# Last stage of a fused transformer block: the residual added by an identity product, statistics read from PSUM, and block 0's k and r from scaled weights

## The chip, the cores and the metric

The kernel runs on one core of one Trainium2 chip. The metric is device time in microseconds; of several runs the median counts. All five engines of the core work from their own queues, in the order in which the program issues to them, and wait for one another by semaphores: TensorE (PE, matrix products, results in PSUM), VectorE (DVE), ScalarE (ACT), GpSimd (POOL) and SyncE (SP, which issues DMAs).

## What is computed

Four residual steps over 2048 tokens of 128 channels: softmax attention, a feed-forward (ffn), linear attention, and the same ffn with the same weights again.

```python
x = x + _L0_attn_a_ref(_layernorm(x), qkv_w, qkv_b, proj_w, proj_b)
x = x + _L0_ffn_ref(_layernorm(x), W_r, W_k, W_v, mu_r, mu_k)
x = x + _L0_attn_b_ref(_layernorm(x), w_qkv, w_proj, b_proj)
x = x + _L0_ffn_ref(_layernorm(x), W_r, W_k, W_v, mu_r, mu_k)
```

The linear attention (16 heads of 8) ends in a division by z and a projection; the ffn mixes each token with the one before it:

```python
out = jnp.einsum('bhde,bhen->bhdn', context, q) * z[:, :, None, :]
return out.transpose(0, 3, 1, 2).reshape(B, N, C) @ w_proj.T + b_proj
...
xr = mu_r * x + (1.0 - mu_r) * x_prev        # x_prev: the token before
xk = mu_k * x + (1.0 - mu_k) * x_prev
r = jax.nn.sigmoid(xr @ W_r.T);  k = jnp.square(jax.nn.relu(xk @ W_k.T))
out = r * (k @ W_v.T)
```

## The kernel before

The 2048 tokens lie in 4 blocks (`CHUNKS`) of 512 tokens, each of 4 tiles of 128. All of `x` stays in SBUF. The first 656 us are the softmax attention, with the first ffn and part of the linear attention tucked into its last steps. The change touches what comes after: the output of the linear attention and the second ffn.

Each engine's program is a hand-written list. In this stage they are:

- TensorE: `lin_out` (L1168) multiplies q by the context of block i; `lin_turn` (L1177) transposes the divided result; `lin_proj` (L1187) projects it into PSUM bank 6; `turn_last` (L1193) transposes the last layernorm's result into bank 7. Then the ffn: `ffn_k`, `ffn_r`, `ffn_v` (L1148 to L1164), with a k product of 512 columns (L1016) and r and v as four products of 128 (L1010). The order is out 0, out 1, turn 0, proj 0, then turn i, out i+1, proj i for i = 1, 2, then the last norm's turn of block 0, turn 3, proj 3, and the ffn (L1196 to L1223). Five filler products (L1209) stand between the last norm's turns of blocks 1 and 2. An fp32 product shows as two records in the trace, a transpose as one.
- DVE: `lin_scale` (L1448) adds epsilon, takes the reciprocal and multiplies; `lin_add` (L1461) adds the projection from PSUM to `x` (L1466) and calls `ln_stats` (L1248), four `bn_stats` (L1255) and four `bn_aggr` (L1258). Order: scale 0, scale 1, add 0, scale 2, add 1, scale 3, add 2, add 3; then `mix` of all blocks (L1382: a difference, then xk, then xr) and `gate_add` of all blocks (L1396).
- GpSimd: `root` (L387) makes the reciprocal root and the shift of each norm from the statistics.
- ScalarE: `store_att3` (L786) copies the turned block out of PSUM, `last_norm` (L790) applies the norm (four instructions), `late_ht` (L719) copies the transposed norm out, `square` (L768) is relu and square of k, `gate` (L779) is tanh of r. Order at L793 to L809.
- SyncE sends each block of `x` out when its `gate_add` is done (L367).

Of the kernel before, what the change touches and what calls it, by code (L numbers as in the profile page):

```python
# [11 lines left out]
P = 128  # L12
# [68 lines left out]

def xt_bank(i):

    return B_OUT if i == CHUNKS - 1 else B_XT + i % 2
# [25 lines left out]
K_COS, K_SIN, K_IDENT, K_BLOCK, K_TOTAL = 0, 64, 128, 256, 384  # L110

# [39 lines left out]
def build(nc, x_in, w_in, k_in, out):  # L151
    ctx = ExitStack()
    with ctx:
# [88 lines left out]
        ksum = kn_raw[:, 2400:2401]  # L242

# [57 lines left out]
        lx_s = sem("lin_added")  # L301
# [71 lines left out]
        def _(pool):  # L373
# [179 lines left out]

            for n in range(UNITS):

                if CHUNKS + 3 <= n + 1 < UNITS:
                    put_max(n + 1)
                if n % QUADS == 0 and n > 0:
                    scale_sums(n // QUADS - 1)
                if n % (2 * QUADS) == 1 and n > 1:  # L560
                    add_proj(n // (2 * QUADS) - 1)
# [11 lines left out]
        def _(act):  # L573
# [145 lines left out]
            def late_ht(norm, i):  # L719

                dst = ht0 if norm == 2 else ht1
                if (norm, i) == (1, 0):
                    act.wait_ge(stacks_s[(UNITS - 1) % 2], turned_by(UNITS - 1, 0))
                store_ht(NORMS.index((norm, i)), dst[:, 1 + i * CW:1 + (i + 1) * CW],
                         B_OUT if norm == 3 else ht_bank(norm, i))
# [63 lines left out]

            def last_norm(i):  # L790
                apply_norm(NORMS.index((3, i)))

            store_att3(0)  # L793
            store_att3(1)
            store_att3(2)
            last_norm(0)
            late_ht(3, 0)
            store_att3(3)
            last_norm(1)
            late_ht(3, 1)  # L800
            last_norm(2)
            late_ht(3, 2)
            last_norm(3)
            square(0)
            late_ht(3, 3)
            gate(0)
# [6 lines left out]
        def _(pe):  # L813
# [200 lines left out]
            def product_k(q, i, k_bank):  # L1014
                pe.wait_ge(mix_s, 2 * q + 1)
                pe.matmul(ps[:, k_bank, :], wcol("k"), xk[:, i % 2, :], start=True, stop=True).then_inc(kk_s, 1)  # L1016

            def product_r(q, i, r_bank):
                pe.wait_ge(mix_s, 2 * q + 2)
                natural(r_bank, ((xr[:, i % 2, :], 0, wcol("r")),)).then_inc(r_s, 1)  # L1020
# [139 lines left out]
            def ffn_v(i):  # L1160
                q = CHUNKS + i
                pe.wait_ge(ks_s, q + 1)
                pe.wait_ge(xf_s, q - 1)
                natural(2 + 3 * (i % 2), ((ks[:, i % 2, :], 0, wcol("v")),)).then_inc(v_s, 1)  # L1164

# [20 lines left out]

            def lin_proj(i):  # L1187
                pe.wait_ge(lta_s, i + 1)
                if i >= 1:
                    pe.wait_ge(lx_s, i)  # L1190
                natural(6, ((att3[:, i % 2, :], 0, wcol("lin_proj")),)).then_inc(lp_s, 1)

            def turn_last(i):  # L1193
                turn_xn(NORMS.index((3, i)))
# [5 lines left out]
            for i in range(1, CHUNKS - 1):  # L1200
                lin_turn(i)
                lin_out(i + 1)
                lin_proj(i)
            turn_last(0)
            lin_turn(CHUNKS - 1)
            lin_proj(CHUNKS - 1)
            turn_last(1)
            pe.wait_ge(ht_s, NORMS.index((3, 2)))
            keep_busy(5)  # L1209
            turn_last(2)  # L1210
            ffn_k(0)
            ffn_r(0)
            ffn_k(1)
            turn_last(3)
            ffn_r(1)
            ffn_v(0)
            ffn_k(2)
            ffn_v(1)
            ffn_r(2)
# [7 lines left out]
        def _(dve):  # L1227
# [20 lines left out]
            def ln_stats(q, i, link=link):  # L1248
                if q >= 1:
                    dve.wait_ge(stats_s, q)  # L1250
                if q >= CHUNKS:
                    dve.wait_ge(xn_s, q - CHUNKS + 1)
                    dve.wait_ge(x1_s, min(i + 1, CHUNKS))
                for t in range(TPC):
                    ins = dve.bn_stats(stats[:, t, :], x[:, i * TPC + t, :])  # L1255
                link(ins)
                for t in range(TPC):
                    ins = dve.bn_aggr(mv[:, q % CHUNKS, t, :], stats[:, t, :])  # L1258
                ins.then_inc(stats_s, 1)
# [122 lines left out]
            def mix(q, i):  # L1382

                dve.wait_ge(ht_s, NORMS.index((1 if q < CHUNKS else 3, i)) + 1)
                if q >= 1:
                    dve.wait_ge(mix_s, 2 * q)
# [74 lines left out]
            def lin_add(i):  # L1461
                t = slice(i * TPC, (i + 1) * TPC)
                dve.wait_ge(lp_s, i + 1)
                if i == 0:
                    dve.wait_ge(xb_s, 2)
                dve.tensor_tensor(x[:, t, :], x[:, t, :], ps[:, 6, :].rearrange("p (t c) -> p t c", t=TPC),  # L1466
                                  ALU.add).then_inc(lx_s, 1)
                dve.wait_ge(lx_s, i + 1)
                ln_stats(3 * CHUNKS + i, i, late_link)
# [4 lines left out]
            lin_add(0)  # L1474
            lin_scale(2)
            lin_add(1)
            lin_scale(3)
            lin_add(2)
            lin_add(3)
            for i in range(CHUNKS):  # L1480
                mix(CHUNKS + i, i)
            for i in range(CHUNKS):
                gate_add(CHUNKS + i, i, 2 + 3 * (i % 2))
# [44 lines left out]
```

## Time and profile before

| | us |
|---|---|
| three timed runs | 722.33, 723.85, 724.2; median 723.85 |
| the profiled execution, its own time | 721.71 |
| its span in the trace | 719.8 |
| TensorE busy in the span | 679.7 (94%) |
| DVE busy | 666.7 (93%) |
| ScalarE busy | 626.4 (87%) |
| GpSimd busy | 257.7 (36%) |

The span is the time from the first to the last instruction or transfer of one profiled execution; its own time is a little longer. The busy shares are means over the whole span, most of which is the softmax attention; the last stage has to be read by itself, from about 684 us on. The times in the rows below are microseconds from the span's start.

### The profile page before, as it was taken

The page shows a single profiled execution, that of the slowest core. Times are in us where ns is not written, and L with a number is a line of the kernel's source. Part 1 is how long each engine was busy: PE and PEld are TensorE (multiplying, and loading weights), DVE is VectorE, ACT ScalarE, POOL GpSimd, SP SyncE. Part 2 cuts the span into 40 slices and gives each one's busy share as a digit, 9 for nine tenths or more (in the row PEclk, how much of TensorE's full clock was granted, in tenths as well). Part 3 has the DMA queues.
Part 4 walks back from the last instruction along what each step waited for, and adds up shares of the span by engine and source line. Part 5 has one row for each costly group of instructions (what it writes and reads, how often), then busy time and mean ns, then how long its engine had stood idle before and what let it go on. Part 6 is the DMA issues. An engine that isn't in the chain of part 4 may idle for free. (4 is left out here: it accounts for less than half of the span.)

```text
span 719.8 us, 19094 instructions
## 1 busy us (share of the span) xinstructions
PE 679.7 (94%) x7859; PEld 266.7 (37%) x7862; DVE 666.7 (93%) x776; ACT 626.4 (87%) x1160; POOL 257.7 (36%) x630
## 2 busy tenths in 40 slices
PE   7679899999999999999999999999999999998876
PEld 4443233333333333333333333333333333345655
DVE  7799799999999999999999999999999999885477
ACT  5549799999999999999999999999999999965345
POOL 7858747677114211411141114111421141221331
PEclk9999999999999999999999999999999999999999
DMA  4001212000000000000000000000000000000002
GB/s 128 9 16 31 45 38 52 17 16 17 16 17 17 16 16 16 17 16 16 17 17 16 17 16 17 17 16 16 17 16 16 17 17 8 9 2 1 1 1 59
DMA packets 50246, 14.93 MB, mean 21 GB/s; under 512 B 45680, under 2 KB 49904, under 8 KB 50160
## 3 DMA queue, kind: packets, MB, share of 16 engines
q1 hardware_dynamic: 50160, 13.72, 8.7%
q8 instruction: 62, 1.02, 0.6%
q14 instruction: 24, 0.20, 0.1%
HBM read 2.29 MB, written 1.05 MB: 5 GB/s over the span
## 5 line engine op out<-in xcount | busy, mean ns | idle before, releaser
L1340 DVE TENSOR_REDUCE mpart<-ps 128x2 f32<-128x1024 f32 x512 | 581.7, 1214 | 15.9 <-PE ps L912 15.7
L706 ACT ACTIVATE probs<-ps 128x512 f32<-128x512 f32 x1024 | 554.3, 595 | 27.9 <-PE ps L977 12.6
L927 PE MATMUL ps<-probs,vt 128*32 128x256 f32 x4096 | 327.6, 392 | 2.2 <-ACT kn_raw L695 2.1
L977 PE MATMUL ps<-qb,kb 64*128 64x256 bf16 x2048 | 204.9, 276 | 7.0 <-DMA qb<-qn_raw 5.1
L912 PE MATMUL ps<-kb,qa 64*128 64x512 bf16 x1024 | 196.4, 381 | 5.9 <-ACT kb L622 3.4
L977 PEld LDWEIGHTS ps<-qb,kb 64*128 64x128 bf16 x2048 | 60.0, 94 | 220.0 <-ACT probs L706 191.5
L927 PEld LDWEIGHTS ps<-probs,vt 128*32 128x32 f32 x4096 | 80.9, 108 | 148.1 <-issue 75.9
L496 POOL TENSOR_SCALAR negm<-mpart 128x8 f32<-128x8 f32 x32 | 7.9, 246 | 264.3 <-DVE mpart L1340 264.3
L912 PEld LDWEIGHTS ps<-kb,qa 64*128 64x128 bf16 x1024 | 50.2, 94 | 30.7 <-ACT kb L622 3.9
L489 POOL TENSOR_TENSOR excess<-mpart,negm 128x8 f32<-128x8 f32 x96 | 19.5, 204 | 90.4 <-DVE mpart L1340 85.1
L539 POOL TENSOR_TENSOR rsum<-first_raw,negone 128x32 f32<-128x32 f32 x7 | 38.2, 5458 | 0.0
L490 POOL TENSOR_SCALAR excess<-excess 128x8 f32<-128x8 f32 x96 | 22.7, 236 | 8.4
L491 POOL TENSOR_TENSOR negm<-negm,excess 128x8 f32<-128x8 f32 x96 | 19.6, 204 | 8.0
L394 POOL TENSOR_SCALAR ve<-mv 128x4 f32<-128x4 f32 x16 | 4.9, 307 | 44.0 <-DVE mv L1258 43.5
L1010 PE MATMUL ps<-w,qn_raw 128*128 128x128 f32 x128 | 16.7, 279 | 2.2 <-DVE qn_raw L1421 2.2
L1267 DVE TENSOR_SCALAR xn<-x,mv,rstd 128x128 f32<-128x128 f32 x36 | 10.0, 347 | 9.5 <-POOL rstd L395 9.5
L395 POOL TENSOR_TENSOR rstd<-ve,neghalf 128x4 f32<-128x4 f32 x16 | 17.9, 1120 | 1.3
L1010 PEld LDWEIGHTS ps<-w,qn_raw 128*128 128x128 f32 x128 | 15.7, 191 | 6.8 <-DVE qn_raw L1421 2.9
L817 PE MATMUL ps<-filler 128*128 128x512 bf16 x55 | 15.0, 408 | 2.4 <-POOL filler L402 1.3
L830 PE MATMUL ps<-kc,xn 128*128 128x128 f32 x64 | 10.1, 284 | 5.8 <-ACT xn L588 4.2
L846 PE MATMUL ps<-w,ht 128*128 128x128 f32 x96 | 13.2, 282 | 1.5 <-ACT ht L577 1.4
L1255 DVE BATCH_NORM_STATS2 stats<-x 128x6 f32<-128x128 f32 x64 | 13.9, 290 | 0.6
(126 smaller groups left out, 388.4 us busy)
## 6 DMA issues: line engine op xcount, KB each, us to landing
x<-x_dram SPq DMA_DIRECT2D x4, 256.0 KB, 6.0
qb<-qn_raw SPq DMA_TRANSPOSE x64, 2.4
out_dram<-x SPq DMA_DIRECT2D x4, 256.0 KB, 2.3
qa<-qn_raw SPq DMA_TRANSPOSE x62, 2.4
w<-w_dram SPq DMA_DIRECT2D x1, 641.0 KB, 7.4
kb<-kn_raw SPq DMA_TRANSPOSE x32, 2.4
w<-w_dram SPq DMA_DIRECT2D x1, 384.0 KB, 5.3
kc<-k_dram SPq DMA_DIRECT2D x1, 192.0 KB, 2.8
```

The source lines that it names most:

```text
L395: ins = pool.tensor_tensor(rstd[:, q % CHUNKS, :], ve[:, :], neghalf[:, :], ALU.pow)
L489: link(pool.tensor_tensor(excess[:, :, :], part, negm[:, :, :], ALU.add))
L490: link(pool.tensor_scalar(excess[:, :, :], excess[:, :, :], 0.0, None, ALU.max))
L491: link(pool.tensor_tensor(negm[:, :, :], negm[:, :, :], excess[:, :, :], ALU.subtract))
L539: link(pool.tensor_tensor(rsum[:, :, :, :], v[:, :, :, :, D], minus, ALU.pow))
L706: act.activation(probs[:, j % PROBS, :], ps[:, bank(key), :], ACT.Exp, scale=SCALE).then_inc(ring_used, 1)
L817: pe.matmul(ps[:, bank, :], filler[:, 0:P], filler[:, :], start=True, stop=True)
L912: last = pe.matmul(ps[:, B_PAIR + 2 * pr + odd, :], qa[rows, n % 2, pr, t * P:(t + 1) * P], kb[rows, 2 * quad_of(n) + pr, j * CW:(j + 1) * ...
L927: last = pe.matmul(ps[32 * h:32 * h + 32, B_OUT, cols], vt[:, 2 * s + half, HQ * quad_of(n) + h, :], probs[:, j % PROBS, half * QW:(half + ...
L977: last = pe.matmul(ps[:, bank(key), half * QW:(half + 1) * QW], kb[rows, 2 * quad_of(n) + h // 2, tile * P:(tile + 1) * P], qb[rows, n % 2 ...
L1010: last = pe.matmul(ps[:, bank, t * width:(t + 1) * width], z[:, at + t * P:at + (t + 1) * P], wt, start=(m == 0), stop=(m == len(groups) - 1))
L1340: dve.tensor_reduce(mpart[:, n % 2, t, 2 * pr:2 * pr + 2, j], ps[:, B_PAIR + 2 * pr:B_PAIR + 2 * pr + 2, :], AX.X, ALU.max).then_inc(pair_ ...
```

## The change

In the output of the linear attention TensorE now adds the residual. For each tile it multiplies `x` by the identity into the bank of the projection and lets the projection's product accumulate onto it; blocks alternate between banks 6 and 7. DVE no longer adds: it takes its statistics straight from PSUM. ScalarE stores the sum to `x` (`store_sum`), after the statistics have been read, and the last norm waits for that store.

In the second ffn, block 0 has no mix on DVE. GpSimd makes four scaled weight matrices in the middle of the softmax attention (W times mu and W times 1 - mu, for r and k), and TensorE makes k and r of block 0 as two accumulating products each, one on the tokens and one on the tokens shifted by one. The orders on TensorE, ScalarE and DVE are written anew, the last norm's turns go to four different banks, and the five filler products are gone.

```diff
@@ -79,6 +79,14 @@
 B_XT = 2
 
 
+def sum_bank(i):
+
+    return 6 + i % 2
+
+
+LAST_BANKS = (0, 2, 6, 7)
+
+
 def xt_bank(i):
 
     return B_OUT if i == CHUNKS - 1 else B_XT + i % 2
...
@@ -240,6 +253,9 @@
         zz = kn_raw[:, 2048:2048 + 2 * TPC * H].rearrange("p (a t h) -> p a t h", a=2, t=TPC)
         ctxm = kn_raw[:, 2200:2200 + C + H]
         ksum = kn_raw[:, 2400:2401]
+        one_mu = kn_raw[:, 2404:2406]
+        w_now = kn_raw[:, 2560:2816].rearrange("p (m c) -> p m c", m=2)
+        w_prev = kn_raw[:, 2816:3072].rearrange("p (m c) -> p m c", m=2)
 
 
         x_in_s = [sem(f"x_loaded{i}") for i in range(CHUNKS)]
@@ -298,7 +314,9 @@
         lt_s = sem("lin_out_turned")
         lta_s = sem("lin_out_stored")
         lp_s = sem("lin_proj_ready")
-        lx_s = sem("lin_added")
+        lx_s = sem("lin_added_stored")
+        ls_s = sem("lin_added_stats")
+        fold_s = sem("scaled_weights_ready")
         out_s = sem("out_written")
 
         block = ctx.enter_context(nc.Block())
@@ -551,10 +569,21 @@
                 tiles = x[:, i * TPC:(i + 1) * TPC, :]
                 pool.tensor_tensor(tiles, tiles, proj.rearrange("p (t c) -> p t c", t=TPC), ALU.add).then_inc(x1_s, 1)
 
+            def scale_weights():
+
+                for done in kdma_s[0] + kdma_s[1]:
+                    pool.wait_ge(done, 16 * TPC)
+                link(pool.tensor_scalar(one_mu, wcol("mu"), -1.0, 1.0, ALU.mult, ALU.add))
+                for m, name in enumerate(("r", "k")):
+                    pool.tensor_scalar(w_now[:, m, :], wcol(name), wcol("mu", m, m + 1), None, ALU.mult)
+                    pool.tensor_scalar(w_prev[:, m, :], wcol(name), one_mu[:, m:m + 1], None, ALU.mult).then_inc(fold_s, 1)
+
             for n in range(UNITS):
 
                 if CHUNKS + 3 <= n + 1 < UNITS:
                     put_max(n + 1)
+                if n == UNITS // 2 + 1:
+                    scale_weights()
                 if n % QUADS == 0 and n > 0:
                     scale_sums(n // QUADS - 1)
                 if n % (2 * QUADS) == 1 and n > 1:
@@ -722,7 +751,7 @@
                 if (norm, i) == (1, 0):
                     act.wait_ge(stacks_s[(UNITS - 1) % 2], turned_by(UNITS - 1, 0))
                 store_ht(NORMS.index((norm, i)), dst[:, 1 + i * CW:1 + (i + 1) * CW],
-                         B_OUT if norm == 3 else ht_bank(norm, i))
+                         LAST_BANKS[i] if norm == 3 else ht_bank(norm, i))
 
             def gate_r(i):
 
@@ -787,23 +816,34 @@
                 act.wait_ge(lt_s, i + 1)
                 act.activation(att3[:, i % 2, :], ps[:, 4 + i % 2, :], ACT.Copy).then_inc(lta_s, 1)
 
+            def store_sum(i):
+                t = slice(i * TPC, (i + 1) * TPC)
+                act.wait_ge(ls_s, i + 1)
+                act.activation(x[:, t, :], ps[:, sum_bank(i), :].rearrange("p (t c) -> p t c", t=TPC),
+                               ACT.Copy).then_inc(lx_s, 1)
+
             def last_norm(i):
+                act.wait_ge(lx_s, i + 1)
                 apply_norm(NORMS.index((3, i)))
 
             store_att3(0)
+            store_sum(0)
             store_att3(1)
+            store_sum(1)
             store_att3(2)
             last_norm(0)
+            store_sum(2)
+            store_att3(3)
             late_ht(3, 0)
-            store_att3(3)
             last_norm(1)
+            store_sum(3)
             late_ht(3, 1)
             last_norm(2)
+            square(0)
             late_ht(3, 2)
+            gate(0)
             last_norm(3)
-            square(0)
             late_ht(3, 3)
-            gate(0)
             for i in range(1, CHUNKS):
                 square(i)
                 gate(i)
...
@@ -1161,7 +1201,20 @@
                 q = CHUNKS + i
                 pe.wait_ge(ks_s, q + 1)
                 pe.wait_ge(xf_s, q - 1)
+                if i == 0:
+                    pe.wait_ge(ln_s, CHUNKS)
                 natural(2 + 3 * (i % 2), ((ks[:, i % 2, :], 0, wcol("v")),)).then_inc(v_s, 1)
+
+            def folded_k():
+
+                pe.wait_ge(ht_s, NORMS.index((3, 0)) + 1)
+                pe.wait_ge(fold_s, 2)
+                pe.wait_ge(ln_s, 3)
+                pe.matmul(ps[:, 1, :], w_now[:, 1, :], ht1[:, 1:1 + CW], start=True, stop=False)
+                pe.matmul(ps[:, 1, :], w_prev[:, 1, :], ht1[:, 0:CW], start=False, stop=True).then_inc(kk_s, 1)
+
+            def folded_r():
+                natural(0, ((ht1, 1, w_now[:, 0, :]), (ht1, 0, w_prev[:, 0, :]))).then_inc(r_s, 1)
 
             pe.wait_ge(ctxm_s, 1)
 
@@ -1184,39 +1237,56 @@
                     last = pe.transpose(ps[:, 4 + i % 2, t * P:(t + 1) * P], at3[:, i % 2, t, :], ident)
                 last.then_inc(lt_s, 1)
 
+            def lin_rest(i, t):
+
+                if t == 0 and i == 0:
+                    pe.wait_ge(xb_s, 2)
+                    pe.wait_ge(xf_s, CHUNKS)
+                if t == 0 and i >= 2:
+                    pe.wait_ge(lx_s, i - 1)
+                pe.matmul(ps[:, sum_bank(i), t * C:(t + 1) * C], ident, x[:, i * TPC + t, :], start=True, stop=False)
+
             def lin_proj(i):
-                pe.wait_ge(lta_s, i + 1)
-                if i >= 1:
-                    pe.wait_ge(lx_s, i)
-                natural(6, ((att3[:, i % 2, :], 0, wcol("lin_proj")),)).then_inc(lp_s, 1)
+
+                for t in range(TPC):
+                    lin_rest(i, t)
+                    if t == 0:
+                        pe.wait_ge(lta_s, i + 1)
+                    last = pe.matmul(ps[:, sum_bank(i), t * C:(t + 1) * C], att3[:, i % 2, t * P:(t + 1) * P],
+                                     wcol("lin_proj"), start=False, stop=True)
+                last.then_inc(lp_s, 1)
 
             def turn_last(i):
-                turn_xn(NORMS.index((3, i)))
+                if i < 2:
+                    pe.wait_ge(ln_s, 3 + i)
+                else:
+                    pe.wait_ge(lx_s, i + 1)
+                turn_xn(NORMS.index((3, i)), LAST_BANKS[i], 0)
 
             lin_out(0)
             lin_out(1)
             lin_turn(0)
             lin_proj(0)
-            for i in range(1, CHUNKS - 1):
-                lin_turn(i)
-                lin_out(i + 1)
-                lin_proj(i)
+            lin_turn(1)
+            lin_out(2)
+            lin_proj(1)
+            lin_turn(2)
+            lin_out(3)
+            lin_proj(2)
             turn_last(0)
-            lin_turn(CHUNKS - 1)
-            lin_proj(CHUNKS - 1)
+            lin_turn(3)
+            lin_proj(3)
+            folded_k()
             turn_last(1)
-            pe.wait_ge(ht_s, NORMS.index((3, 2)))
-            keep_busy(5)
+            folded_r()
             turn_last(2)
-            ffn_k(0)
-            ffn_r(0)
             ffn_k(1)
+            ffn_v(0)
+            ffn_r(1)
             turn_last(3)
-            ffn_r(1)
-            ffn_v(0)
             ffn_k(2)
+            ffn_r(2)
             ffn_v(1)
-            ffn_r(2)
             ffn_k(3)
             ffn_r(3)
             ffn_v(2)
@@ -1245,15 +1315,19 @@
                 ins.then_inc(late_chain, 1)
                 dve.wait_ge(late_chain, late_links[0])
 
-            def ln_stats(q, i, link=link):
+            def ln_stats(q, i, link=link, of=None):
                 if q >= 1:
                     dve.wait_ge(stats_s, q)
                 if q >= CHUNKS:
                     dve.wait_ge(xn_s, q - CHUNKS + 1)
                     dve.wait_ge(x1_s, min(i + 1, CHUNKS))
                 for t in range(TPC):
-                    ins = dve.bn_stats(stats[:, t, :], x[:, i * TPC + t, :])
-                link(ins)
+                    ins = dve.bn_stats(stats[:, t, :], x[:, i * TPC + t, :] if of is None else of[:, t, :])
+                if of is not None:
+                    ins.then_inc(ls_s, 1)
+                    dve.wait_ge(ls_s, i + 1)
+                else:
+                    link(ins)
                 for t in range(TPC):
                     ins = dve.bn_aggr(mv[:, q % CHUNKS, t, :], stats[:, t, :])
                 ins.then_inc(stats_s, 1)
...
@@ -1458,28 +1532,25 @@
                                   v[:, :, 0:C].rearrange("p t (h d) -> p t h d", h=H),
                                   zz[:, 1].unsqueeze(3).broadcast_to([P, TPC, H, D]), ALU.mult).then_inc(ln_s, 1)
 
-            def lin_add(i):
-                t = slice(i * TPC, (i + 1) * TPC)
+            def lin_stats(i):
                 dve.wait_ge(lp_s, i + 1)
-                if i == 0:
-                    dve.wait_ge(xb_s, 2)
-                dve.tensor_tensor(x[:, t, :], x[:, t, :], ps[:, 6, :].rearrange("p (t c) -> p t c", t=TPC),
-                                  ALU.add).then_inc(lx_s, 1)
-                dve.wait_ge(lx_s, i + 1)
-                ln_stats(3 * CHUNKS + i, i, late_link)
+                ln_stats(3 * CHUNKS + i, i, of=ps[:, sum_bank(i), :].rearrange("p (t c) -> p t c", t=TPC))
 
 
             lin_scale(0)
             lin_scale(1)
-            lin_add(0)
+            lin_stats(0)
             lin_scale(2)
-            lin_add(1)
+            lin_stats(1)
             lin_scale(3)
-            lin_add(2)
-            lin_add(3)
-            for i in range(CHUNKS):
-                mix(CHUNKS + i, i)
-            for i in range(CHUNKS):
+            lin_stats(2)
+            lin_stats(3)
+            dve.wait_ge(lx_s, CHUNKS)
+            mix(CHUNKS + 1, 1)
+            mix(CHUNKS + 2, 2)
+            gate_add(CHUNKS, 0, 2)
+            mix(CHUNKS + 3, 3)
+            for i in range(1, CHUNKS):
                 gate_add(CHUNKS + i, i, 2 + 3 * (i % 2))
 
 
```

## Rows read from the trace of the kernel before

**Rows 1.** Busy us by stretch: PE, PEld, DVE, ACT, POOL; then granted clock, DMA.

```profile
695.00:700.00 5.00, 3.29 (x24) 2.40 (x22) 4.16 (x15) 3.51 (x9) 3.15 (x8) 1.00 0.01 2
...
710.00:715.00 5.00, 4.99 (x39) 4.32 (x38) 3.36 (x6) 3.26 (x6) 0.00 (x0) 1.00 0.37 108
```

**Rows 2.** Timeline, DVE's round in the linear output (start us, us, engine line operation).

```profile
692.70 0.68 DVE L1466 TENSOR_TENSOR x<-x,ps 128x512 f32<-128x512 f32 x1
...
693.41 0.87 DVE L1255 BATCH_NORM_STATS2 stats<-x 128x6 f32<-128x128 f32 x4
...
694.61 0.19 DVE L1455 TENSOR_SCALAR kn_raw<-ps 128x64 f32<-128x64 f32 x1
...
696.03 0.68 DVE L1466 TENSOR_TENSOR x<-x,ps 128x512 f32<-128x512 f32 x1
```

**Rows 3.** Timeline, TensorE from the last transpose on.

```profile
706.14 0.66 PE L830 MATMUL ps<-kc,xn 128*128 128x128 f32 x4 [0.61 <-ACT xn L588]
...
706.63 1.95 PE L1010 MATMUL ps<-w,qn_raw 128*128 128x128 f32 x16
...
708.42 1.02 PE L1016 MATMUL ps<-first_raw,w 128*128 128x512 f32 x2
...
711.29 1.02 PE L1016 MATMUL ps<-first_raw,w 128*128 128x512 f32 x2
...
712.15 2.84 PE L1010 MATMUL ps<-w,qn_raw 128*128 128x128 f32 x24
```

**Rows 4.** Timeline, first projections with their neighbours, and block 3's statistics.

```profile
687.51 0.60 ACT L788 ACTIVATE kn_raw<-ps 128x512 f32<-128x512 f32 x1 [4.64 <-PE ps L1184]
...
688.16 1.16 PE L1010 MATMUL ps<-w,kn_raw 128*128 128x128 f32 x8 [0.69 <-ACT kn_raw L788]
...
689.15 0.60 PE L1184 MATMUL ps<-kc,kn_raw 128*128 128x128 f32 x4
...
689.79 0.60 ACT L788 ACTIVATE kn_raw<-ps 128x512 f32<-128x512 f32 x1 [1.69 <-PE ps L1184]
690.07 0.87 DVE L1255 BATCH_NORM_STATS2 stats<-x 128x6 f32<-128x128 f32 x4
...
690.57 1.05 PE L1010 MATMUL ps<-w,kn_raw 128*128 128x128 f32 x8
...
699.46 0.87 DVE L1255 BATCH_NORM_STATS2 stats<-x 128x6 f32<-128x128 f32 x4
```

**Rows 5.** Timeline, ScalarE from the last norm on.

```profile
704.43 1.65 ACT L588 ACTIVATE xn<-x,shift,rstd 128x128 f32<-128x128 f32 x4 [1.20 <-POOL shift L399]
...
705.99 0.57 ACT L774 ACTIVATE qn_raw<-ps 128x512 f32<-128x512 f32 x1
...
706.59 0.63 ACT L777 ACTIVATE qn_raw<-qn_raw 128x512 f32<-128x512 f32 x1
...
707.13 0.58 ACT L577 ACTIVATE qn_raw<-ps 128x512 f32<-128x512 f32 x1
707.61 0.59 ACT L784 ACTIVATE qn_raw<-ps 128x512 f32<-128x512 f32 x1
...
708.09 0.60 ACT L774 ACTIVATE qn_raw<-ps 128x512 f32<-128x512 f32 x1
```

**Rows 6.** Timeline, three instructions of DVE: from PSUM, first mix, last add.

```profile
683.26 0.29 DVE L1443 TENSOR_TENSOR kn_raw<-kc,ps 128x128 f32<-128x128 f32 x1 [5.33 <-PE ps L1067]
...
700.66 0.66 DVE L1390 TENSOR_TENSOR kn_raw<-qn_raw 128x512 f32<-128x512 f32 x1
...
716.40 0.69 DVE L1402 SCALAR_TENSOR_TENSOR x<-kn_raw,x 128x512 f32<-128x512 f32 x1
```

**Rows 7.** Groups by line from 683 us on: busy us, mean ns, idle before.

```profile
L1255 DVE BATCH_NORM_STATS2 stats<-x 128x6 f32<-128x128 f32 x16 | 3.5, 281 | 0.1
```

**Rows 8.** Timeline, GpSimd in the middle of the softmax attention.

```profile
358.11 0.24 POOL L496 TENSOR_SCALAR negm<-mpart 128x8 f32<-128x8 f32 x1 [12.10 <-DVE mpart L1340]
...
369.90 0.79 POOL L542 TENSOR_TENSOR first_raw<-first_raw,rsum 128x128 f32<-128x128 f32 x2
```

More of the change, by code:

```diff
@@ L110, with mixed @@
 K_COS, K_SIN, K_IDENT, K_BLOCK, K_TOTAL = 0, 64, 128, 256, 384
+def mixed(q):
+    return 2 * (q if q <= CHUNKS else q - 1)
 def chunk_of(n):
@@ L1014, in product_k @@
             def product_k(q, i, k_bank):
-                pe.wait_ge(mix_s, 2 * q + 1)
+                pe.wait_ge(mix_s, mixed(q) + 1)
                 pe.matmul(ps[:, k_bank, :], wcol("k"), xk[:, i % 2, :], start=True, stop=True).then_inc(kk_s, 1)
             def product_r(q, i, r_bank):
-                pe.wait_ge(mix_s, 2 * q + 2)
+                pe.wait_ge(mix_s, mixed(q) + 2)
                 natural(r_bank, ((xr[:, i % 2, :], 0, wcol("r")),)).then_inc(r_s, 1)
@@ L1385, in mix @@
                 if q >= 1:
-                    dve.wait_ge(mix_s, 2 * q)
+                    dve.wait_ge(mix_s, mixed(q))
                 if q >= 2:
```

## The prediction

> **What bounds the kernel now.** I read the busy table by stretch first [rows 1], since the change touches only the last 36 us of a 719.8 us span; everything earlier stays as it is. In 695 to 700 us no engine is full (DVE 4.16 of 5 us, TensorE 3.29), while in 710 to 715 us TensorE is (4.99). So there are two limits, one after the other.
>
> Then the timeline of the linear attention's output [rows 2]. There DVE goes from one instruction to the next: for each block the residual add (L1466), four statistics (L1255), their aggregate (L1258), then the next block's division (L1455 to L1457), and the following add starts at 696.03, 3.33 us after the last at 692.70. The gaps between are 0.02 to 0.1 us: this loop is DVE's. The projection that it waits for was ready earlier.
>
> Third, the timeline from 706 us [rows 3]: the transpose of the last block (L830, 706.14), then k, r and v products, one after the other, until 714.99 (712.15 + 2.84). DVE's last add ends at 717.09 (716.40 + 0.69) [rows 6]. That is 2.10 us after TensorE's last product. The profiled execution took 721.71 us, 719.8 of it span; what follows 717.09 (the last output transfer and 1.9 us outside the span) doesn't change. So I follow the end of DVE's last add.
>
> **The change, step by step.** *Up to 688.16 nothing moves.* One identity product fits into TensorE's wait for ScalarE's copy of the first turned block, so block 0's projection still starts at 688.16 [rows 4].
>
> *The projection grows.* Before: four products, 8 records, 1.16 us [rows 4]. Now four identity products join; only the first lies ahead of the wait, since TensorE's queue is in order and the wait stands between the two products of tile 0. So 14 records follow the wait. Runs of 16 and 24 records took 1.95 and 2.84 us [rows 3], 0.11 a record; 6 x 0.11 = 0.66, so 1.16 becomes 1.83 us. An identity product as a true fp32 matmul has no row; the nearest are these (same shape, also one weight load each). Lower bound: the price of a transpose, one record a tile, 0.66 us for four [rows 3], which takes off three records a block.
>
> *The add leaves DVE, and its place is taken by that.* Block 0's statistics start at 688.16 + 1.83 + 0.03 = 690.02, against 690.07 [rows 4]: even. The trade of 0.7 us of DVE for 0.66 us of TensorE would pay only if DVE stayed the bound.
>
> *It doesn't: a new loop forms on ScalarE.* The sum must be stored by ScalarE, and the code queues this store (of block i) ahead of the copy of block i+1's turned output (L788). The store waits for the statistics to have read the bank. Queued behind it stands exactly the copy for which the next projection waits. Before, that copy of block 1 ran at 689.79 [rows 4], early. Now one round is: statistics 0.87 [rows 2], hand-over 0.03, store to next start 0.48 (from a copy to the next start, 707.13 to 707.61 [rows 5]), copy 0.60 + 0.05 to the projection's start (687.51 to 688.16 [rows 4]), projection 1.83 + 0.03: 3.89 us. Three rounds: 690.02 + 11.67 = 701.69 for block 3's statistics, against 699.46 [rows 4]. That is **+2.2 us**. DVE's own need in a round (statistics, aggregate, division: some 2.6 us [rows 2]) hides in it; TensorE's other work (a turn, an output product) too.
>
> *Statistics from PSUM* have no row. Lower bound: as from SBUF, 0.87 for four. Nearest PSUM row of 128 elements: L1443 at 0.29 us [rows 6], against 0.28 for one of L1255 from SBUF [rows 7]. Upper bound: four at 0.29 without overlap, 1.14, so +0.27 in each of three rounds, +0.8. I take 0.87, since these two rows differ by 0.01.
>
> Here the Trainium skill speaks against the change: "VectorE: DVE Perf Modes", section on the TRN2 errata, gives a VectorE instruction a larger fixed cost where it reads PSUM (120 cycles against 58). By it, as an estimate, each statistic costs 65 ns more, four 0.26, three rounds 0.8 us. The rows disagree (0.29 against 0.28), so the sum doesn't use it; it stands among the rivals.
>
> *Block 0's mix leaves DVE, two longer products come.* Before, DVE's first mix ran at 700.66, right after the statistics [rows 6]; 2.1 us of DVE are saved. In its place TensorE runs k of block 0 as two 512-wide products, 2 x 0.86 us and 0.1 to start [rows 3], right behind the last projection, which it leaves at about 701.5, and ahead of the turn of block 1. That turn is ready before, but now starts at 703.3 and ends at 703.97. r of block 0 (16 records, 1.79) follows, beside ScalarE's work. The five filler products (L817) go; TensorE is denser here, and the granted clock was 1.00 (its higher level, 2.4 GHz) even in the stretch with 3.29 of 5 us busy [rows 1]. So I cost that at nothing; were the lower level (1.2 GHz) granted, each product would take up to twice as long.
>
> *Then ScalarE is the bound.* From 703.99, in its order: copy of block 1 (0.48), norm 2 (1.56), relu and square of block 0 (0.60 + 0.54), copy of block 2 (0.48), gate 0 (0.48), norm 3 (1.65), each from start to start [rows 5]: 5.79, so norm 3 ends at 709.78, and block 3's turn is at 709.82, against 706.14 [rows 3]: +3.68. GpSimd's last root, which before held up norm 3 by 1.20 us [rows 5], is done long before.
>
> *What TensorE gets back.* Behind that turn stand now k, r, v, k, r, v, v: one r and one v fewer than before, since r and v of the earlier blocks moved ahead. Two groups of 8 records are 1.79 us (706.63 to 708.42 [rows 3]). v of block 1 waits some 0.2 us for its square (turn 0.69, copy 0.48, relu 0.60, square 0.63 after 709.82). So the last product ends at 714.99 + 3.68 - 1.79 + 0.2 = 717.1, and the last add 2.1 us later: 719.2 against 717.09: **+2.1**.
>
> *Scaled weights* on GpSimd in the middle of the main loop: five small instructions, four of 128x128, the nearest 0.40 each (0.79 for two, L542 [rows 8]), so some 2 us, after that unit's maxima are put and ahead of a projection's add that nobody needs soon. GpSimd waits 12.10 us in such a unit [rows 8]. Nothing, with that cover. New waits on the weights are long met.
>
> Profiled execution: 721.71 + 2.1 = 723.8. It lay below the three timed runs (722.33 to 724.2, median 723.85); on that median, 723.85 + 2.1 = 725.95, rounded to **725.9 us**, a ratio of 1.0029. About 0.3% (2.2 us) is what a measurement of this kernel can tell from no change, so the forecast lies on that border.
>
> **The rivals.** *Identity products are hidden or cheap (not slower).* If they cost a transpose's record, 4 x 0.33 us go: +0.8. If they hide wholly (TensorE has gaps in this stage [rows 1]), 4 x 0.66: -0.5, within 0.3%: 724.0 in the middle. Against: the wait stands behind the first of them only. *Statistics from PSUM are dear (slower still):* +0.27 in three rounds, +2.9 in all, 726.7. Against it speaks L1443 [rows 6]. The rule of the Trainium skill above ("VectorE: DVE Perf Modes", the TRN2 errata) would give the same 0.8. *ScalarE's order doesn't bind (faster side):* if the turned block's copy went ahead of the store, a round would be TensorE's own work, a turn and an output product in 1.42 (689.15 to 690.57 [rows 4]) and 16 records in 1.8, some 3.3 in all, as long as DVE's round now; three rounds lose 0.59 each, which leaves +0.3. With hidden identity products too, three rounds 0.66 shorter still: -1.7, 722.2. Against: nothing on ScalarE's timeline runs out of order. That the change does less than it says (block 0's fold gaining nothing) is in the forecast: it saves DVE time that is no bound by then.
>
> **How the numbers follow.** Forecast +2.1: 0.70, halved by the border (slower 0.36, same 0.34). Dear statistics: 0.13 (slower 0.12, same 0.01). Identity hidden or cheap: 0.11 (same 0.10, faster 0.01). ScalarE's order not binding: 0.06 (same 0.03, and faster 0.03, as the runs' spread can carry -1.7 past the border). Slower 0.48, same 0.48, faster 0.04. Range: from 723.6 (leaving out the -1.7 and part of the hidden case) to 727.8 (+2.9, and 1.0 for the runs' own spread, which was 1.9 wide). A median of the timed runs should lie in it 8 times in 10.
>
> **What would show it.** Right: store and copy of the next turned block back to back on ScalarE, adds gone, block starts of the statistics 3.9 us apart, the last ones near 701.7; projections of 1.8 us; the k product of block 0 between the last projection and block 1's turn; ScalarE without gaps from 704 to 709.8; the last turn near 709.8 and TensorE full behind it. Wrong: statistics well over 0.9 us for four; projections of 1.2 to 1.5 us; the copy ahead of the store; a granted clock under 1.0 before 715 us.

## The result, and the profile after

The changed kernel takes 1.0027 times as long as the one before, with a 95% interval of 1.0015 to 1.0039: between 1.1 and 2.8 us more, 2.0 in the middle. The median of its runs is 724.71 us, that of the kernel before, timed beside it, 723.48 us; the medians differ by 1.23 us, the means of the twenty runs of each by 1.91. So it is a little slower, just at the border of what a measurement of this kernel can tell from no change.

One profiled execution says more, if it is read from the place where the two kernels part. I call *the stage* what lies between the first output product of the linear attention and the end of DVE's last add. In the kernel before it runs from 683.94 to 717.09 us, 33.15 us. Here are its two ends in the changed kernel, from the timeline (start us, us, engine, line, operation):

```profile
684.69 2.23 PE L1226 MATMUL ps<-kn_raw,qn_raw 128*128 128x144 f32 x16 [0.72 <-DVE kn_raw L1520]
...
719.21 0.69 DVE L1476 SCALAR_TENSOR_TENSOR x<-kn_raw,x 128x512 f32<-128x512 f32 x1
```

719.90 - 684.69 = 35.21 us: the stage is 2.06 us longer. The span grew by 2.8 us (722.6 against 719.8); the other 0.75 lies ahead of the stage, which starts that much later, in code that the change leaves alone but for the scaled weights; the last section shows that it isn't theirs either.

Where the stage got longer shows in the first of its two halves. The timeline of one round of the linear output, after:

```profile
690.78 0.89 DVE L1325 BATCH_NORM_STATS2 stats<-ps 128x6 f32<-128x128 f32 x4 [1.62 <-PE ps L1255]
...
691.70 0.60 ACT L822 ACTIVATE x<-ps 128x512 f32<-128x512 f32 x1 [2.85 <-DVE stats L1325]
...
692.20 0.59 ACT L817 ACTIVATE kn_raw<-ps 128x512 f32<-128x512 f32 x1
...
692.84 0.49 PE L1255 MATMUL ps<-w,kn_raw 128*128 128x128 f32 x2 [0.46 <-ACT kn_raw L817]
...
694.71 0.89 DVE L1325 BATCH_NORM_STATS2 stats<-ps 128x6 f32<-128x128 f32 x4 [0.97 <-PE ps L1255]
...
698.64 0.89 DVE L1325 BATCH_NORM_STATS2 stats<-ps 128x6 f32<-128x128 f32 x4 [0.97 <-PE ps L1255]
...
702.57 0.89 DVE L1325 BATCH_NORM_STATS2 stats<-ps 128x6 f32<-128x128 f32 x4 [2.62 <-PE ps L1255]
```

The four releasers close a ring: ScalarE's store (L822) waits for DVE's statistics, the copy of the next turned block (L817) starts right behind the store, TensorE's projection (L1255) waits for that copy, and the next statistics wait for the projection. A round is 3.93 us, three times over. In the kernel before the same copy of block 1 ran from 689.79 to 690.39, the projection followed at 690.57 [rows 4], and DVE's add that reads it started only at 692.70 [rows 2]: DVE didn't wait in the first two rounds, which were 3.34 and 3.33 us. In the third, which has no division, it waited 0.71 us for the projection, and the round was 2.72 us. Timeline before:

```profile
698.74 0.69 DVE L1466 TENSOR_TENSOR x<-x,ps 128x512 f32<-128x512 f32 x1 [0.71 <-PE ps L1010]
```

The last block's statistics now start 17.88 us into the stage, against 15.52 [rows 4].

The second half, after:

```profile
702.37 1.02 PE L1213 MATMUL ps<-qn_raw,kn_raw 128*128 128x512 f32 x2
...
703.23 1.02 PE L1214 MATMUL ps<-qn_raw,kn_raw 128*128 128x512 f32 x2
...
704.08 0.60 PE L870 MATMUL ps<-kc,xn 128*128 128x128 f32 x4
...
704.72 0.60 ACT L606 ACTIVATE qn_raw<-ps 128x512 f32<-128x512 f32 x1 [0.63 <-PE ps L870]
...
705.21 1.64 ACT L617 ACTIVATE xn<-x,shift,rstd 128x128 f32<-128x128 f32 x4
...
708.85 1.64 ACT L617 ACTIVATE xn<-x,shift,rstd 128x128 f32<-128x128 f32 x4
...
710.64 0.63 PE L870 MATMUL ps<-kc,xn 128*128 128x128 f32 x4 [0.37 <-ACT xn L617]
```

Block 0's two long k products (L1213, L1214) stand ahead of block 1's turn (L870 at 704.08). ScalarE then works without a gap from 704.72 to the end of norm 3, and the last turn is at 710.64: 25.95 us into the stage, against 22.20 [rows 3], 3.75 later. Behind it TensorE has one r and one v product less, so that the end is only 2.06 later.

### The profile page after: what moved, and what is told of

Read it like the earlier page. It is cut to its first block and busy times, and to the rows that moved or that the text cites. A ratio compares the mean times of both kernels' runs of the same rounds, so it can differ in the third digit from the quotient of the medians.

```text
span 722.6 us, 19174 instructions
## 1 busy us (share of the span) xinstructions
PE 684.5 (95%) x7897; PEld 271.7 (38%) x7899; DVE 662.8 (92%) x769; ACT 628.2 (87%) x1164; POOL 258.1 (36%) x635
## 3 DMA queue, kind: packets, MB, share of 16 engines
HBM read 2.29 MB, written 1.05 MB: 5 GB/s over the span
## 5 line engine op out<-in xcount | busy, mean ns | idle before, releaser
L514 POOL TENSOR_SCALAR negm<-mpart 128x8 f32<-128x8 f32 x32 | 7.8, 245 | 262.5 <-DVE mpart L1414 262.5
L952 PEld LDWEIGHTS ps<-kb,qa 64*128 64x128 bf16 x1024 | 50.3, 94 | 32.6 <-ACT kb L651 3.9
L507 POOL TENSOR_TENSOR excess<-mpart,negm 128x8 f32<-128x8 f32 x96 | 19.4, 202 | 90.8 <-DVE mpart L1414 85.6
L509 POOL TENSOR_TENSOR negm<-negm,excess 128x8 f32<-128x8 f32 x96 | 19.4, 202 | 8.0
L870 PE MATMUL ps<-kc,xn 128*128 128x128 f32 x64 | 9.9, 280 | 4.6 <-ACT xn L617 3.1
L886 PEld LDWEIGHTS ps<-w,ht 128*128 128x128 f32 x96 | 11.8, 191 | 3.4 <-ACT ht L606 2.8
```

The costliest lines, as they stand in the source:

```text
L507: link(pool.tensor_tensor(excess[:, :, :], part, negm[:, :, :], ALU.add))
L509: link(pool.tensor_tensor(negm[:, :, :], negm[:, :, :], excess[:, :, :], ALU.subtract))
L886: last = pe.matmul(ps[:, bank, t * C:(t + 1) * C], ht0[:, 1 + tile * P:1 + (tile + 1) * P], wcol("qkv", m * C, (m + 1) * C), start=True, s ...
L952: last = pe.matmul(ps[:, B_PAIR + 2 * pr + odd, :], qa[rows, n % 2, pr, t * P:(t + 1) * P], kb[rows, 2 * quad_of(n) + pr, j * CW:(j + 1) * ...
```

## The experiments

Each kernel is the changed one or the one before with one edit or two. The stage is read from each kernel's own profile, as above, from one profile of each: it is much sharper than the times of whole runs. Rounds are the distances of the statistics' starts; the last turn is counted from the stage's start.

| kernel | stage, us | rounds, us | last turn, us | time against before (95% interval) |
|---|---|---|---|---|
| before | 33.15 | 3.34, 3.33, 2.72 | 22.20 | 1 |
| changed | 35.21 | 3.93, 3.93, 3.93 | 25.95 | 1.0027 (1.0015 to 1.0039) |
| copy first | 33.51 | 3.21, 3.27, 3.60 | 24.25 | 1.0001 (0.9983 to 1.0019) |
| turn first | 34.72 | 3.93, 3.93, 3.93 | 25.46 | 1.0037 (1.0016 to 1.0058) |
| identity ahead | 32.64 | 3.27, 3.25, 3.37 | 23.37 | 0.9975 (0.9953 to 0.9997) |
| identity ahead and copy first | 32.25 | 3.17, 3.27, 2.97 | 22.99 | 0.9991 (0.9973 to 1.001) |
| fold only | 32.08 | 3.33, 3.34, 2.72 | 22.79 | 0.9983 (0.9966 to 1.0) |
| sum only | 35.36 | 3.93, 3.93, 3.93 | 24.63 | 1.0049 (1.0032 to 1.0066) |
| identity ahead, copy first, norm on DVE | 31.31 | 3.17, 3.27, 2.97 | 22.05 | 0.9952 (0.9934 to 0.997) |
| fold and norm on DVE | 31.23 | 3.34, 3.33, 2.72 | 22.00 | 0.9966 (0.9948 to 0.9984) |

**Copy first.** Does ScalarE's order close the ring?

```diff
             store_att3(0)
-            store_sum(0)
             store_att3(1)
-            store_sum(1)
+            store_sum(0)
             store_att3(2)
+            store_sum(1)
             last_norm(0)
-            store_sum(2)
             store_att3(3)
+            store_sum(2)
```

> The changed kernel with one edit: ScalarE copies the turned block i+1 ahead of the store of block i's sum. Measure: the stage, from the first output product of the linear attention to the end of DVE's last add; it is 33.15 us in the kernel before (683.94 to 717.09) and 35.21 in the changed one (684.69 to 719.90). Theory A (the loop through ScalarE's order): the statistics' rounds fall from 3.93 to about 3.4 us and the stage to about 33.6. Rival B (TensorE's longer projection alone costs the time, whatever ScalarE's order): rounds and stage stay, 35.2. Rival C (the fold's longer product ahead of block 1's turn costs it): 35.2 as well.

ScalarE's timeline and DVE's of that kernel:

```profile
690.91 0.89 DVE L1325 BATCH_NORM_STATS2 stats<-ps 128x6 f32<-128x128 f32 x4 [1.62 <-PE ps L1255]
...
691.35 0.60 ACT L817 ACTIVATE kn_raw<-ps 128x512 f32<-128x512 f32 x1 [2.35 <-PE ps L1237]
691.84 0.59 ACT L822 ACTIVATE x<-ps 128x512 f32<-128x512 f32 x1
...
694.12 0.89 DVE L1325 BATCH_NORM_STATS2 stats<-ps 128x6 f32<-128x128 f32 x4 [0.24 <-PE ps L1255]
```

The copy (L817) no longer has the statistics ahead of it: it starts 0.44 us after them, while they run, and the store follows. The first round falls from 3.93 to 3.21 us, the stage from 35.21 to 33.51 (expected 33.6). Rivals B and C, for which nothing would have moved, fall.

**Turn first.** What does the folded k product cost by standing ahead of block 1's turn?

```diff
-            folded_k()
             turn_last(1)
+            folded_k()
             folded_r()
```

> The changed kernel with one edit: the last norm's turn of block 1 goes ahead of block 0's folded k product on TensorE. The same stage (33.15 before, 35.21 changed). Rival C (the fold in front of the turn is the main cost): the 1.72 us of the two long products leave the chain whole, stage about 33.5. Theory A: the turn waits for its norm anyway, only some 0.6 us come back, 34.6; rounds stay at 3.93.

34.72: only 0.49 of the two products' 1.72 us come back, and the rounds stay. Timeline of that kernel, the turns of blocks 1 and 2:

```profile
706.18 0.63 PE L870 MATMUL ps<-kc,xn 128*128 128x128 f32 x4 [0.27 <-ACT xn L617]
...
710.15 0.60 PE L870 MATMUL ps<-kc,xn 128*128 128x128 f32 x4
```

Block 1's turn is 18.10 us into the stage, 1.29 earlier than in the changed kernel (19.39). But block 0's k now stands with its r between these two turns, and from block 1's turn to the last one it is 7.36 us, against 6.56. The place of the fold is a small cost, not the cause.

**Identity ahead.** Are the identity products on the path because three of four lie behind the wait?

```diff
-                pe.matmul(ps[:, sum_bank(i), t * C:(t + 1) * C], ident, x[:, i * TPC + t, :], start=True, stop=False)
+                pe.matmul(ps[:, sum_bank(i), :], ident, x[:, i * TPC:(i + 1) * TPC, :].rearrange("p t c -> p (t c)"),
+                          start=True, stop=False)
...
-                for t in range(TPC):
-                    lin_rest(i, t)
-                    if t == 0:
-                        pe.wait_ge(lta_s, i + 1)
+                lin_rest(i)
+                pe.wait_ge(lta_s, i + 1)
+                for t in range(TPC):
                     last = pe.matmul(ps[:, sum_bank(i), t * C:(t + 1) * C], att3[:, i % 2, t * P:(t + 1) * P],
-                                     wcol("lin_proj"), start=False, stop=True)
+                                     wcol("lin_proj"), start=False, stop=(t == TPC - 1))
```

> The changed kernel with one edit: the identity product of a block is one product of 512 columns that stands ahead of the wait for the turned block, and the four projection products accumulate onto it. Same sums. Theory A (three of four identity products lie behind the wait and so on the path): projection after the wait back to 1.17 us, rounds near 3.3, stage about 32.6. Rival D (TensorE has no room for the identity product ahead of the wait, so that it only moves): rounds 3.7 or more, stage 34.5 or more. Rival C: 35.2 less at most 0.5.

TensorE's timeline of two rounds there, with ScalarE's copy between:

```profile
688.65 1.02 PE L1247 MATMUL ps<-x,kc 128*128 128x512 f32 x2
...
688.85 0.59 ACT L817 ACTIVATE kn_raw<-ps 128x512 f32<-128x512 f32 x1
...
689.51 1.15 PE L1255 MATMUL ps<-w,kn_raw 128*128 128x128 f32 x8
...
691.92 1.02 PE L1247 MATMUL ps<-x,kc 128*128 128x512 f32 x2
```

One identity product of 512 columns (L1247) runs while ScalarE copies, and takes TensorE only 0.86 us, from 688.65 to the projection's start. The projection follows without a wait and is short again. 32.64 (expected 32.6): 2.57 us are back, and the stage is 0.51 us shorter than before. Of the 2.57, 0.68 stand ahead of the ring, as block 0's projection is shorter too (its statistics start 5.41 us into the stage, not 6.09); the rest is in the rounds. Rival D falls. Note that ScalarE's order is that of the changed kernel here: a store still stands ahead of the copy, and does little harm once the projection is short (0.39 us, by the next kernel).

**Both.**

> The edits of the run with the copy first and of the run with the identity product ahead of the wait, together. Theory A: both lie on the same loop, so that they don't add up: DVE's own 2.6 us and TensorE's 3.2 us are what is left of a round; rounds about 3.2, stage about 32.2, 1 us under the kernel before. If the two costs were independent, 35.21 - 1.6 - 2.6 = 31.0.

32.25. Alone the two edits bring 1.70 and 2.57 us, together 2.96 and not 4.27: they cut the same ring. What is left of the first two rounds is TensorE's own row of turn, output product, identity and projection, some 3.2 us.

**The two halves of the change, each alone.** *Fold only* keeps the kernel before up to the last statistics (`x` added by DVE, one bank for the turns), and has the scaled weights, the folded k and r and the new order of the second ffn:

```diff
-            for i in range(CHUNKS):
-                mix(CHUNKS + i, i)
-            for i in range(CHUNKS):
+            dve.wait_ge(lx_s, CHUNKS)
+            mix(CHUNKS + 1, 1)
+            mix(CHUNKS + 2, 2)
+            gate_add(CHUNKS, 0, 2)
+            mix(CHUNKS + 3, 3)
+            for i in range(1, CHUNKS):
                 gate_add(CHUNKS + i, i, 2 + 3 * (i % 2))
```

> The kernel before with only the second half of the change: scaled weights, block 0's k and r as two accumulating products each, and the new order of the second ffn; the residual is added by DVE as before, the turns go to one bank as before. Stage (33.15 us in the kernel before, 35.21 in the changed one). Theory A (the fold is a small gain and the sum on TensorE is the loss): about 32.3. Rival C (the fold is the loss): above 33.15, about 34.

*Sum only* is the changed kernel with the reverse of this edit, and with the second ffn's order of the kernel before but without its filler products.

> The changed kernel without its second half: residual by the identity product, statistics from PSUM, store by ScalarE; block 0 has its mix on DVE and its k and r products as in the kernel before, with the order of the second ffn of before and no filler products. Stage (33.15 before, 35.21 changed). Theory A: the whole loss is here, about 35.4. Rival C: near 33.2. If the filler products had held the clock up, its granted share would fall under 1.0 here and the stage would be longer than 36.

The sum alone makes the stage 2.21 us longer (35.36); the fold alone makes it 1.07 us shorter (32.08). So the loss is in the sum, as theory A has it. But together they give +2.06, not 2.21 - 1.07 = +1.14: beside the sum the fold is worth only 0.15 us. (Both kernels are without the five filler products, which in the kernel before end 0.27 us ahead of a turn that waits for ScalarE, so that leaving them out moves neither.) The last turn tells why. With the fold alone that turn is 0.59 us later than before (22.79 against 22.20), and TensorE has about 1.8 us less to do behind it. With both it is 1.32 us later than with the sum alone (25.95 against 24.63), for the same saving. Nearly all of the 1.32 lies ahead of block 1's turn, where the folded k stands: that turn is 19.39 us into the stage with both and 18.10 with the sum alone (705.24 less 687.14), and from there to the last turn it is 6.56 and 6.53 us.

TensorE in that second kernel, by stretch (busy us of TensorE, its weight loads, DVE, ScalarE and GpSimd, then granted clock and DMA), and its turns of blocks 1 and 2:

```profile
705.00:710.00 5.00, 1.94 (x10) 1.30 (x11) 4.54 (x13) 3.35 (x9) 2.92 (x4) 1.00 0.00 0
...
705.24 0.63 PE L868 MATMUL ps<-kc,xn 128*128 128x128 f32 x4 [0.27 <-ACT xn L615]
...
708.69 0.63 PE L868 MATMUL ps<-kc,xn 128*128 128x128 f32 x4 [2.82 <-ACT xn L615]
```

Without the filler products TensorE sits idle for 2.82 us ahead of block 2's turn and is busy for 1.94 of 5 us, yet the granted clock, the share of full speed that TensorE got, stays at 1.00, the higher level (2.4 GHz). In this place the filler products were not what kept it.

**What is left behind the ring.** If ScalarE's unbroken row sets the last turn, taking a norm from it must show (on top of the two edits together):

```diff
             last_norm(1)
...
-            last_norm(2)
             square(0)
...
+            dve.wait_ge(xn_s, NORMS.index((3, 2)))
+            ln_apply(NORMS.index((3, 2)), 2)
             dve.wait_ge(lx_s, CHUNKS)
             mix(CHUNKS + 1, 1)
```

> The run with the copy first and the identity product ahead of the wait, and beside it block 2's last norm on DVE (four instructions of 0.28 us between the statistics and block 1's mix) in the place of ScalarE's 1.6 us. Theory A, second part (behind the loop ScalarE's unbroken row of copies, norms, squares and gates sets the last turn): stage about 31.2 us, 1 us under the same without it, and about 1.9 us under the kernel before. If TensorE or DVE were the bound there, no change: 32.2.

31.31, 0.94 less than without it, and the last turn 0.94 earlier (22.05 against 22.99). DVE does the norm between the statistics and the mix:

```profile
702.00 0.38 DVE L1332 BATCH_NORM_AGGREGATE mv<-stats 128x2 f32<-128x6 f32 x4
702.41 1.11 DVE L1341 TENSOR_SCALAR xn<-x,mv,rstd 128x128 f32<-128x128 f32 x4
704.00 0.69 DVE L1464 TENSOR_TENSOR kn_raw<-qn_raw 128x512 f32<-128x512 f32 x1 [0.48 <-issue]
```

Four instructions of 1.11 us in all, against 1.64 on ScalarE, in a place where DVE waited 1.62 us without it: the mix starts 17.76 us into the stage, against 17.75. This kernel is faster than the one before, by 0.3 to 0.7%.

Is the sum on TensorE worth anything once it is repaired? The last kernel leaves it out and keeps the fold and DVE's norm:

> The kernel with the fold alone (residual added by DVE, 32.08 us in the stage) and block 2's last norm on DVE, as in the run with the repaired sum and DVE's norm (31.31 us). Theory A: the repaired sum on TensorE (32.25 with the fold) is worth nothing beside the fold alone (32.08), so this one is as short without it: about 31.2 us. Rival E: DVE has room for the norm only because the sum took the add from it; then the norm here pushes block 1's mix back and the stage stays at 32 us or more.

31.23 us: as short without the sum. With the sum and without it the stage differs by less than 0.2 us (31.31 and 31.23; 32.25 and 32.08), so Rival E falls, and the whole first half of the change, even repaired in this way, gains nothing here.

## Why the prediction was right

It gave 725.9 us and a ratio of 1.0029; measured are 1.0027 and 724.71 us, the latter beside a kernel before at 723.48 and not 723.85. That the two ratios agree so closely is in part luck: the interval is 1.7 us wide, and the ratios of other kernels here miss their own stage by up to 1.6 us (with the norm on DVE: 0.9952, some 3.5 us, for a stage 1.84 us shorter). What bears the prediction out is the stage. Point by point, in the stage's own time (forecast less 683.94, measured less 684.69):

- *Block 0 even.* Forecast: statistics at 6.08; measured 6.09, before 6.13. The identity products took just what the add gave back.
- *The ring.* Forecast three rounds of 3.89, measured 3.93. The 0.04 are 0.02 in the statistics (0.89 for 0.87) and 0.02 from the store's start to the copy's (0.50 for 0.48); what is left cancels. Forecast last statistics 17.75, measured 17.88. That it is a ring on ScalarE's order and on the products behind the wait is shown by the runs with the copy first and with the identity ahead.
- *Statistics from PSUM.* The price from the nearest rows held: the sixteen statistics take 286 ns each on the mean, against 281 [rows 7].

```profile
L1325 DVE BATCH_NORM_STATS2 stats<-ps 128x6 f32<-128x128 f32 x16 | 3.6, 286 | 6.2 <-PE ps L1255 6.2
```

The Trainium skill ("VectorE: DVE Perf Modes", section on the TRN2 errata) gives a PSUM input a fixed cost larger by 62 cycles; that would be, as an estimate, 65 ns each, and the trace shows 5. Here the measurement decides, and the rival of the dear statistics falls.

- *Fold ahead of the turn.* Forecast: block 1's turn starts 19.4 us into the stage; measured 19.39. That standing there costs little on balance was not forecast in so many words; the run with the turn first shows 0.49 us.
- *ScalarE's row.* Forecast 5.79 us, norm 3 ending at 25.84; measured 704.72 to 710.49, 5.77, ending at 25.80. The last turn: forecast 25.88, measured 25.95. That this row is the bound is shown in the repaired kernel, by the run with DVE's norm; in the changed kernel itself it is read from the row without gaps.
- *TensorE's rest.* Forecast: the end at 35.26, measured 35.21.
- *Scaled weights at nothing.* They take 2.6 us and not 2, since an instruction of 128x128 is 0.60 us and not 0.40. The add behind them ends at 388.52, and then GpSimd waits 8.10 us for DVE ahead of its next maxima (L514). Timeline of GpSimd:

```profile
384.91 0.62 POOL L578 TENSOR_SCALAR kn_raw<-w 128x128 f32<-128x128 f32 x1
385.51 0.61 POOL L579 TENSOR_SCALAR kn_raw<-w,kn_raw 128x128 f32<-128x128 f32 x1
...
387.25 1.27 POOL L570 TENSOR_TENSOR x<-x,first_raw 128x512 f32<-128x512 f32 x1
396.62 0.24 POOL L514 TENSOR_SCALAR negm<-mpart 128x8 f32<-128x8 f32 x1 [8.10 <-DVE mpart L1414]
```

- *Filler products at nothing.* Right: in every one of these kernels the granted clock is 1.00 in each stretch of 5 us from 685 to 715 us, with 1.94 of 5 us busy at the least; from 715 to 720 us, where TensorE's work ends or has ended, it is lower in six of the ten.

Two rivals had the right size, but in the changed kernel itself they did not happen. ScalarE's order not binding was put at +0.3 us in the stage; the run with the copy first has +0.36. Wholly hidden identity products were put at -0.5; the run with the identity ahead has -0.51. Both took an edit of the code: in the changed kernel's trace the store runs ahead of the copy and the products behind the wait, as written. (The round of the first of them adds up to 1.42 + 1.8 = 3.2 us and was called 3.3; measured are 3.21, 3.27 and 3.60.)

What it did not say is that the fold by itself is a gain of 1.07 us. It called DVE's saved mix worthless because DVE is no bound by then. Indeed that gain is TensorE's, behind a last turn that is even later. But the mix may have one more price, which the prediction doesn't count. In the kernel before, where DVE mixes right behind its statistics, GpSimd's four instructions for block 3's root take 3.57 us, and norm 3 waits 1.20 us for them [rows 5]; with the fold alone they take 2.29 us, and norm 3 doesn't wait for them. Their first and last, before:

```profile
700.83 0.58 POOL L393 TENSOR_SCALAR shift<-mv 128x4 f32<-128x4 f32 x1 [0.79 <-DVE mv L1258]
...
703.74 0.66 POOL L399 TENSOR_TENSOR shift<-shift,rstd 128x4 f32<-128x4 f32 x1
```

and with the fold alone:

```profile
704.04 0.24 POOL L411 TENSOR_SCALAR shift<-mv 128x4 f32<-128x4 f32 x1 [0.79 <-DVE mv L1310]
...
705.77 0.56 POOL L417 TENSOR_TENSOR shift<-shift,rstd 128x4 f32<-128x4 f32 x1
```

No run changes the mix alone, so that it is the mix that stretches them is likely and not shown.

## What to carry to other kernels

Work that is moved off the bound engine has to be looked at for the queue it lands in: here the add left DVE, and the store that replaced it on another engine stood ahead of the very copy that the next round waits for, so that a pipeline with slack became a ring of four waits. A wait between the first and second of eight products puts six of them on the path; one long product that needs nothing of what is awaited belongs ahead of the wait, where here it ran beside ScalarE's copy. And two edits that are each a gain or a loss alone may not add up: time each half.

## What the runs showed of the hardware

The stage is alike to a few hundredths of a microsecond from run to run where the code is alike: the first statistics start 6.09, 6.09, 6.09 and 6.08 us into it in the four kernels with the products in their old places. What comes ahead of it is not: the stage starts at 682.02 us in one profile (identity ahead) and at 688.08 in another (turn first), though the code ahead of it is the same. Against that scatter of 6 us a change of 1 or 2 us in the times of whole runs needs many runs, while one profile of the stage shows it at once.

Most of the scatter arises early. GpSimd's seventh group of maxima starts at 155.05 us in the earliest of the ten profiles (identity ahead) and at 159.51 in the latest (turn first); from there to its 31st group all ten take 440.4 to 440.7 us. That also clears the scaled weights, which are made at 384.62 us: the changed kernel takes 440.56 us over that stretch and the one before 440.54, and 0.73 of the 0.75 us by which its stage starts later are there at the beginning of the stretch. In the changed kernel:

```profile
157.62 0.24 POOL L514 TENSOR_SCALAR negm<-mpart 128x8 f32<-128x8 f32 x1 [1.46 <-DVE mpart L1414]
...
598.18 0.25 POOL L514 TENSOR_SCALAR negm<-mpart 128x8 f32<-128x8 f32 x1 [5.87 <-DVE mpart L1414]
```

and before:

```profile
156.89 0.25 POOL L496 TENSOR_SCALAR negm<-mpart 128x8 f32<-128x8 f32 x1 [1.42 <-DVE mpart L1340]
...
597.43 0.25 POOL L496 TENSOR_SCALAR negm<-mpart 128x8 f32<-128x8 f32 x1 [5.85 <-DVE mpart L1340]
```

The late starts go with a lower granted clock ahead of the stage. In the latest profile it is 0.96 in the first 40 us, 0.94 in the next 40 and 0.97 from 640 to 680 us, in the earliest 1.00, 0.96 and 1.00. Why it differs between executions of the same code stays open.
